# Expert routing in a two-layer transformer kernel: counting by two products and a scan, scatters dealt by the length of the products, three steps reordered

**Profile.** How to read it: one execution, slowest core, us unless ns; L and a number is a source line. 1 busy time by engine, 2 the same in 40 slices (tenths; PEclk the granted TensorE clock), 3 DMA queues, 4 the chain that set the end, 5 groups by cost and what they waited for, 6 DMA issues and landing times. The chain is left out here.

```text
span 530.5 us, 9594 instructions
## 1 busy us (share of the span) xinstructions
PE 484.4 (91%) x3186; PEld 397.9 (75%) x3186; DVE 285.6 (54%) x649; ACT 201.3 (38%) x448; POOL 231.8 (44%) x306
## 2 busy tenths in 40 slices
PE   3799999878979999598999999999998899899897
PEld 3577776556767777376999999999987577676686
DVE  3588985632053222134545545545526779998643
ACT  2365775356530011100332332332322356665550
POOL 2403444034331657412997553333324566753340
PEclk9899999989989999799999999999999899999899
DMA  8998300020000222399912333222028300000004
GB/s 300 370 423 274 13 1 1 1 80 2 0 0 12 84 75 105 105 327 334 268 35 71 107 94 92 74 70 81 33 71 254 112 2 0 1 2 1 2 20 140
DMA packets 48896, 53.52 MB, mean 101 GB/s; under 512 B 15281, under 2 KB 43250, under 8 KB 48594
## 3 DMA queue, kind: packets, MB, share of 16 engines
q1 hardware_dynamic: 34066, 22.49, 15.4%
q0 software_dynamic: 7424, 19.67, 11.0%
q10 hardware_dynamic: 7360, 10.75, 6.4%
HBM read 35.78 MB, written 17.12 MB: 100 GB/s over the span
## 5 line engine op out<-in xcount | busy, mean ns | idle before, releaser
L136 POOL TENSOR_TENSOR rstd<-var,mhalf 128x2 f32<-128x2 f32 x32 | 22.3, 696 | 104.9 <-DVE var L129 104.9
L1225 PE MATMUL banks<-w_hi,xgT_hi 128*128 x156 | 54.8, 352 | 1.7 <-ACT xgT_hi L876 1.6
L1053 ACT ACTIVATE hg<-banks 128x352 f32<-128x352 f32 x39 | 18.1, 464 | 96.8 <-PE banks L1229 87.0
L451 DVE TENSOR_REDUCE mx<-banks 128x16 f32<-128x1024 f32 x32 | 39.0, 1220 | 29.0 <-PE banks L295 28.8
L1398 DVE TENSOR_TENSOR hgT_lo<-banks,hgT_hi 128x256 fp32r<-128x256 f32 x78 | 24.1, 351 | 56.0 <-ACT hgT_hi L1060 54.6
L1226 PE MATMUL banks<-wd,xgT_hi 128*128 x156 | 50.4, 324 | 0.0
L1165 PE MATMUL banks<-sdn,big 128*128 128x256 f32 x192 | 47.9, 395 | 0.0
L1165 PEld LDWEIGHTS banks<-sdn,big 128*128 128x128 f32 x192 | 34.3, 191 | 12.9 <-issue 9.3
L295 PE MATMUL banks<-kvb,qT 64*128 64x256 f32 x256 | 36.7, 404 | 7.9 <-DVE ps L454 3.7
L147 ACT ACTIVATE xn<-x,shift,rstd 128x256 f32<-128x256 f32 x64 | 35.0, 602 | 20.2 <-POOL shift L138 19.9
L957 POOL DMA_INDIRECT expert_rows_in<-xn,slot x32 | 31.3, 978 | 22.3 <-PE banks L1165 9.4
(11 more groups left out here) (229 smaller groups left out, 1144.5 us busy)
## 6 DMA issues: line engine op xcount, KB each, us to landing
w_hi<-in_egu POOLq DMA_DIRECT2D x2, 2816.0 KB, 21.5
expert_rows_in<-zeros SPq DMA_DIRECT2D x1, 5304.0 KB, 41.0
xn<-expert_rows_in SPq DMA_DIRECT2D x39, 128.0 KB
y_all<-choices_out SPq DMA_DIRECT2D x16, 256.0 KB, 4.9
wd<-in_egu ACTq DMA_DIRECT2D x8, 352.0 KB, 9.7
wd<-in_egu ACTq DMA_DIRECT2D x4, 704.0 KB, 13.0
out_x<-x SPq DMA_DIRECT2D x8, 256.0 KB, 2.1
x<-in_x ACTq DMA_DIRECT2D x2, 768.0 KB, 10.0
```

The source lines that it names most:

```text
L451: nc.vector.tensor_reduce(mx, heads(psS), AX.X, ALU.max).then_inc(max_done.sem, 1)
L1225: nc.tensor.matmul(to, xgT_hi[:, c, k, :], hi, start=(k == 0), stop=False)
```

**Timings so far.**

| what | before |
| --- | --- |
| time, median of 3 (lowest to highest) | 535.63 us (532.56 to 537.88) |
| profiled execution: time, span | 532.23 us, 530.5 us |
| mean granted TensorE clock | 0.977 of full speed |
| busy: PE, PEld, DVE, ACT, POOL | 484.4, 397.9, 285.6, 201.3, 231.8 us |
| PE busy, 146 to 159 us of the span | 9.18 of 13 us, granted clock 0.87 |
| PE busy, 212 to 225 us of the span | 6.76 of 13 us, granted clock 0.74 |
| scatters (POOL, L957) | 32 instructions, 31.3 us busy, from 170.24 us to 220.89 us of the span |

**Computes.**

```python
def _L0_ffn_ref(x, gate_w, experts_gate_up, experts_down, shared_gate_w, shared_up_w, shared_down_w, shared_expert_gate_w):
    x_flat = x.reshape(Bx * Tx, H)                      # 2048 rows of 256
    scores = jax.nn.softmax(x_flat @ gate_w.T, axis=-1) # 8 experts
    _, topk_ids = jax.lax.top_k(scores, 2)
    w = scores * jax.nn.one_hot(topk_ids, E).sum(axis=1)
    gu = jnp.einsum('nh,eih->nei', x_flat, experts_gate_up)
    g, u = (gu[..., :I], gu[..., I:])                   # I = 352
    out = jnp.einsum('nei,ehi->neh', jax.nn.silu(g) * u, experts_down)
    out = jnp.einsum('neh,ne->nh', out, w)
    shared = jax.nn.silu(x_flat @ shared_gate_w.T) * (x_flat @ shared_up_w.T) @ shared_down_w.T  # inner size 704
    return out + jax.nn.sigmoid(x_flat @ shared_expert_gate_w.T) * shared

x = x + _L0_xattn_ref(_layernorm(x), ctx, ctx, ...)
x = x + _L0_ffn_ref(_layernorm(x), ...)
x = x + _L1_xattn_ref(_layernorm(x), ctx, ctx, ...)
x = x + _L1_ffn_ref(_layernorm(x), ...)
```

**Patch.** Six things are done. The sixteen broadcast products that add up earlier tiles' choices are replaced by one product with ones (`totals`, every tile's count by expert) and a running sum on VectorE over tiles (`inc`, restarted at each expert by zeros in `step`); one product with the triangle gives the rank inside a tile. The counting products stand behind the first quarter of the first down product. The scatters' semaphores are picked by an estimated length of each product (6 or 11) over the list up to the tenth quarter of down. The slots are handed to GpSimd ahead of the blocks' experts, which get a semaphore of their own. On ScalarE, silu and the copy of a step come before the normalising of later rows, and the softmax's exponentials one step earlier; on VectorE the statistics of rows 3 come earlier. The first turning of expert rows moves into the last down product.

```diff
--- before.py
+++ after.py
@@ -774,8 +774,13 @@
         cmp_n = spare[:, 0:E * NT].rearrange("p (e t) -> p e t", e=E)
         cmp_b = spare[:, E * NT:E * NT + NE * E].rearrange("p (c e) -> p c e", e=E)
         be_f = sb("be_f", [P, NE])
+        inc, step = [mem["xn"][:, 0, 0, n * E * NT:(n + 1) * E * NT].rearrange("p (e t) -> p e t", e=E) for n in range(2)]
+        step_made = sem("step_made")
+        rank = psum[6][:, 0:NT * E].rearrange("p (t e) -> p t e", e=E)
+        totals = psum[6][:, NT * E:2 * NT * E].rearrange("p (e t) -> p e t", e=E)
         be = sb("be", [1, NE], I32)
         one8 = sb("one8", [P, E])
+        block_known = sem("block_known")
         cst, rt, ex_done, masked, ranked, routed, scattered = (
             sem("cst"), sem("rt"), sem("ex_done"), sem("masked"), sem("ranked"), sem("routed"), sem("scattered"))
         g_ready, u_ready, silu_done, h_done, d_ready, sh_added = (
@@ -938,22 +943,38 @@
                                         act_s[rows, n % 2, :], ALU.mult).then_inc(h_done, 1)
 
             rstd2(3)
+            wait(pool, events["xt_ready"], NU)
+            nc.gpsimd.memset(step[:, :, :], 1.0).then_inc(step_made, 1)
             rstd2(4)
+            pool.wait_ge(step_made, 1)
+            nc.gpsimd.memset(step[:, :, 0:1], 0.0).then_inc(step_made, 1)
             for n in range(2 * KS):
                 hidden(n)
                 if n + 5 < NU:
                     rstd2(n + 5)
-            pool.wait_ge(routed, 1)
+            halves = lambda first, end: [(s, n, 6) for u in range(first, end) for s, n in ((g_ready, u + 1), (u_ready, ups(u + 1)))
+                                         if s is g_ready or u % KS < KS - 1]
+            downs = lambda first, end: [(d_ready, n, 11) for n in range(first, end)]
+            products = downs(1, 5) + halves(2 * KS, 2 * KS + 2) + downs(5, 9) + halves(2 * KS + 2, 4 * KS) + downs(9, 11)
+            length = sum(w for _, _, w in products)
+
+            def product_of(n):
+
+                reached = 0
+                for s, count, w in products:
+                    if reached * 2 * NT >= n * length:
+                        return s, count
+                    reached += w
+                return products[-1][0:2]
+
+            pool.wait_ge(masked, 1)
             pool.wait_ge(rows_zeroed, 32)
-
-            halves = lambda first, end: [(s, n) for u in range(first, end) for s, n in ((g_ready, u + 1), (u_ready, ups(u + 1)))]
-            products = ([(d_ready, 3), (d_ready, 4)] + halves(2 * KS, 2 * KS + 2) + [(d_ready, n) for n in range(5, 9)]
-                        + halves(2 * KS + 2, 3 * KS + 4))
             for j in range(2):
                 nc.gpsimd.tensor_copy(xn2w[:, :, D:D + 2], tag[:, j, :, :]).then_inc(w_placed, 1)
                 pool.wait_ge(w_placed, j + 2)
+                pool.wait_ge(routed, 1)
                 for t in range(NT):
-                    pool.wait_ge(*products[(j * NT + t) * len(products) // (2 * NT)])
+                    pool.wait_ge(*product_of(j * NT + t))
                     pool.indirect_dma_start(xg_dram[:, :], bass.IndirectOffsetOnAxis(ap=slot[:, j, t:t + 1], axis=0),
                                             xn2w[:, t, :], None, bounds_check=SLOTS - 1).then_inc(scattered, 16)
                 pool.wait_ge(scattered, 16 * NT * (j + 1))
@@ -1025,12 +1046,13 @@
                 wait(act, u_ready, ups(n + 1))
                 nc.scalar.activation(up_s[0:SR[n % KS], n % 2, :], bank[rows, :], ACT.Copy).then_inc(u_copied, 1)
 
-            normalise2(3)
             for n in range(2 * KS):
+                silu(n)
+                copy_up(n)
+                if n == 0:
+                    normalise2(3)
                 if n + 4 < NU:
                     normalise2(n + 4)
-                silu(n)
-                copy_up(n)
                 if 3 <= n + 2 < NU:
                     copy_turned(n + 2)
                 if n in LOGITS_AT:
@@ -1038,7 +1060,7 @@
                     act.wait_ge(lgT_ready, g + 1)
                     wait(act, lg_ready, g - 1)
                     nc.scalar.activation(lgT[g % 2], psum[6][0:EP, :], ACT.Copy).then_inc(lgT_copied, 1)
-                if n == LOGITS_AT[-1] + 2:
+                if n == LOGITS_AT[-1] + 1:
 
                     act.wait_ge(rt, 2)
                     nc.scalar.activation(hot["p"][:, :, :], hot["p"][:, :, :], ACT.Exp).then_inc(ex_done, 1)
@@ -1153,7 +1175,15 @@
                                                mem["ident"][0:EP, 0:EP])
                 last.then_inc(lg_ready, 1)
 
-            def down(g):
+            def rank_choices():
+
+                pe.wait_ge(masked, 1)
+                pe.wait_ge(cst, 9)
+                nc.tensor.matmul(rank, before[:, :], hot["mask"][:, :, :], start=True, stop=True)
+                nc.tensor.matmul(totals, ones[:, :], hot["mask"][:, :, :].rearrange("p t e -> p e t"), start=True,
+                                 stop=True).then_inc(ranked, 1)
+
+            def down(g, between=None):
                 if g < 2:
                     wait(pe, h_done, KS * g + KS)
                 else:
@@ -1166,6 +1196,8 @@
                                                     hT[0:SR[j], (g + 1) % 2, j, (2 * c + t) * P:(2 * c + t + 1) * P],
                                                     sdn[0:SR[j], j, :], start=(j == 0), stop=(j == KS - 1))
                         last.then_inc(d_ready, 1)
+                        if between is not None and between[0] == 2 * c + t:
+                            between[1]()
 
             turn2(3)
             for n in range(2, 2 * KS):
@@ -1179,18 +1211,7 @@
                     logits(LOGITS_AT.index(n))
 
 
-            rank = psum[6][:, 0:(NT + 1) * E].rearrange("p (t e) -> p t e", e=E)
-            pe.wait_ge(masked, 1)
-            pe.wait_ge(cst, 9)
-            for t in range(NT):
-                nc.tensor.matmul(rank[:, t + 1:NT + 1, :], ones[:, :],
-                                 hot["mask"][:, t:t + 1, :].to_broadcast([P, NT - t, E]),
-                                 start=(t == 0), stop=False, skip_group_check=True)
-            nc.tensor.matmul(rank[:, 0:1, :], before[:, :], hot["mask"][:, 0:1, :], start=False, stop=False,
-                             skip_group_check=True)
-            nc.tensor.matmul(rank[:, 1:NT, :], before[:, :], hot["mask"][:, 1:NT, :], start=False, stop=True,
-                             skip_group_check=True).then_inc(ranked, 1)
-            down(0)
+            down(0, (0, rank_choices))
             for n in range(2 * KS, 2 * KS + 2):
                 up(n)
             down(1)
@@ -1198,14 +1219,15 @@
                 up(n)
             down(2)
             pe.wait_ge(silu_done, 4 * KS)
-            transpose_rows(0)
-            down(3)
+            down(3, (1, lambda: transpose_rows(0)))
 
 
             pe.wait_ge(w_hi_in, 16 * KD)
             pe.wait_ge(h2_done, 2 * KS)
             NR = 4
             expert_of = [[pe.alloc_register(f"expert{c}_{n}") for n in range(NR)] for c in range(2)]
+
+            pe.wait_ge(block_known, 1)
 
             def load_experts(b):
 
@@ -1334,27 +1356,28 @@
                          tag[:, 1, :, 0], hot["hot2"][:, :, :], col["kmax"][:, :]), [P, NT, E], -2.0)
             v.tensor_tensor(hot["mask"][:, :, :], hot["hot1"][:, :, :], hot["hot2"][:, :, :], ALU.add).then_inc(masked, 1)
             dve.wait_ge(ranked, 1)
-            rank = psum[6][:, 0:(NT + 1) * E].rearrange("p (t e) -> p t e", e=E)
-            link(v.tensor_copy(cnt[:, 0, :], rank[:, NT, :]))
-
-            link(v.tensor_tensor(cmp_n[:, :, :], cnt[:, 0, :].unsqueeze(2).to_broadcast([P, E, NT]),
+            flat = lambda a: a.rearrange("p e t -> p (e t)")
+            dve.wait_ge(step_made, 2)
+            link(v.tensor_tensor_scan(flat(inc[:, :, :]), flat(step[:, :, :]), flat(totals), 0.0, ALU.mult, ALU.add))
+            link(v.tensor_tensor(cmp_n[:, :, :], inc[:, :, NT - 1:NT].to_broadcast([P, E, NT]),
                                  thr[:, :].unsqueeze(1).to_broadcast([P, E, NT]), ALU.is_gt))
             link(v.tensor_reduce(cnt[:, 1, :], cmp_n[:, :, :], AX.X, ALU.add))
+            link(v.tensor_tensor(inc[:, :, :], inc[:, :, :], totals, ALU.subtract))
             link(v.tensor_tensor_scan(cnt[:, 2, :], one8[:, :], cnt[:, 1, :], 0.0, ALU.mult, ALU.add))
             link(v.tensor_tensor(cnt[:, 3, :], cnt[:, 2, :], cnt[:, 1, :], ALU.subtract))
-            link(v.tensor_scalar(cnt[:, 3, :], cnt[:, 3, :], float(P), None, ALU.mult))
-            link(v.tensor_tensor(hot["slots"][:, :, :], rank[:, 0:NT, :],
-                                 cnt[:, 3, :].unsqueeze(1).to_broadcast([P, NT, E]), ALU.add))
+            link(v.scalar_tensor_tensor(inc[:, :, :], cnt[:, 3, :].unsqueeze(2).to_broadcast([P, E, NT]), float(P),
+                                        inc[:, :, :], ALU.mult, ALU.add))
+            link(v.tensor_tensor(hot["slots"][:, :, :], rank, inc[:, :, :].rearrange("p e t -> p t e"), ALU.add))
```

(6 more changed lines are left out.)

**Predicted.** TensorE was taken to set the touched stage's pace, idle nearly all in a few waits. Gains 5 + 3.8 + 3 + 6 = 18 us, some 2 us back: 535.6 - 18 + 2 = 520 us, range 510 to 530.

**Outcome.** Change in run time: -3.4%.

| | before | after |
| --- | --- | --- |
| median (lowest to highest) | 534.1 us (530.72 to 537.88) | 516.77 us (512.01 to 518.58) |
| ratio, 95% interval | | 0.966 [0.956, 0.976] |
| profiled execution: time, span | 532.23, 530.5 us | 518.32, 516.2 us |
| mean granted TensorE clock | 0.977 | 0.980 |

What follows compares the result with a forecast made beforehand.

Steps and rivals of the forecast that it cites:

- The count, 5 us: In the first down product: sixteen broadcast products, 5.37 us, go and two of about 0.46 us replace them; about 5 us gained.
- the wait for the mask, 3.8 us: After the first two groups: a quarter of down (3 us) ahead of the count and earlier softmax cover TensorE's 3.8 us wait.
- The start of the shared products, 3.0 us: At the shared products' start: silu and the copy before normalising other rows close TensorE's 3.0 us wait for pw.
- The stall of 6.2 us on a hidden product: In the shared products: TensorE waits 6.2 us for VectorE's hidden product; scatters dealt further apart remove it, 6 us gained.
- What may come back, 2 us: Ahead of the experts: scatters end under the third down product, GpSimd fetches down weights later; some 2 us lost again.
- The slower rival: In the shared products: spread scatters meet more VectorE products, three 6.2 us stalls, late down weights; 542 us, slower 0.04.

**Why the prediction was right, and which of its reasons was not.**

The forecast was 520 us, in 510 to 530; 516.77 us came. The main cause of the gain is the count: with the count alone put into the kernel before (two products and a running sum, placed behind the first quarter of a down product, slots handed on early, softmax one step earlier) the kernel took 518.25 us. Its control, the kernel before with only TensorE's two waits on a block's expert written as constants, as all experiment kernels have them, took 532.58 us.

- *The count, 5 us, and the wait for the mask, 3.8 us.* Right. From the end of the second group to the end of the first down product TensorE took 21.5 us before and 12.6 us after: 8.9 us less, in the profiled executions, where the two terms add up to 8.8. The sum was too small for executions in which the clock stayed down longer behind the wait for the mask: in the control the same stage took 26.2 us, so that 13.6 us were to be had.
- *The start of the shared products, 3.0 us.* Right for its stage: that wait closed, and the stage became 3.6 us shorter, in all kernels with the new order of silu and in none without it. What of it reaches the end no run shows alone: the kernel with the count alone and the kernel after with the old dealing put back differ by this order and by where the first expert rows are turned, and took 518.25 and 516.05 us.
- *The stall of 6.2 us on a hidden product, put down to scatters issued back to back.* This step failed. The forecast let the new dealing (which product's semaphore holds back each scatter) take it away. It is gone after the change, and 8.2 us with it (50.2 to 42.0 us for that stage, clock included). But it is gone too in the kernel after with the old dealing put back, in the kernel before with the count alone, which also keeps the old dealing, and in the control, where no instruction of this stage differs from the kernel before: in all three, sixteen scatters go one each 1.28 us and no hidden product is waited for. So back-to-back scatters do not make the stall, and the dealing is not what took it away. What made it in the profiled execution before was not found; GpSimd too stood 2.83 us there for an event that the profile calls remote. Nor is it known whether the other executions of before had it, since one was profiled; the control without it takes nearly the same time, ratio 0.9974 [0.9941, 1.0008].
- *What may come back, 2 us, because late scatters delay the experts' down weights.* The place was right, the wait was not, and the size was off: from the start of the third down product to the first expert product it took 24.2 us before and 31.5 us after, 7.3 us lost. TensorE stands 5.2 us for the first expert rows, which the forecast did not name, and the half of down behind it takes 8.04 in place of 5.94 us. The last three scatters go while the experts' weights load, and take 7.3 us to land in place of 2.5. The down weights are the wait behind that one: it shows where the rows come in time, 6.1 us in the kernel after with the dealing's list ended at the last gate product, and so earlier. This is why the stall's going was worth so little: in the control the stage with the stall is 8.2 us shorter and this one 9.3 us longer.
- *The slower rival*, scatters that stall VectorE wherever they meet it, is refuted by the same runs: no profiled execution but that of the kernel before shows such a stall.

Behind these terms lies a chain that the forecast did not price: first scatter, 32 scatters, landing, fetch. With the old dealing the first expert rows are turned 62 to 64 us after the first scatter: 173.4 to 236.4 us in the control, 159.3 to 221.4 us with the count alone, 156.5 to 220.1 us with the old dealing put back into the kernel after. TensorE waits for them in all three. Measured from the last scatter the distance is 14 to 17 us, in these three (220.6, 206.5 and 203.7 us) and wherever else TensorE waits for the rows, so what pays is what brings the last scatter forward. In the old dealing the last one follows the first by 47.2 us each time. The count brought both forward by 14.1 us, and its kernel became 14.3 us faster. The new dealing alone brought the last one forward by 3.4 us (220.6 to 217.2 us), since its list begins at the first quarter of down in place of the third, and the rows by 5.1 us (231.2 us): 527.89 us against 532.58. On top of the count it spreads the scatters over a longer time, the first at 155.7 and the last at 209.8 us, and its gain there is not separable from nothing.

Bringing the last scatter forward stops paying where the next chain ends. Ending the dealing's list early in the kernel after, to get the rows in time, gained nothing: 514.03 against 512.51 us for the kernel after with constants. The wait for rows went, and TensorE waited 6.1 us for VectorE, which sat 8.10 us behind the experts' down weights. GpSimd loads those only after the last scatter has landed, yet they come at nearly the same time whether that scatter is early or late: VectorE's work on them starts 126.9 us after attention's last output product in the kernel after, 127.1 us with the early end, 128.1 us with the old dealing put back. With the early end the load is issued at 210.0 in place of 217.2 us, and its transfers of 640 and 480 KB take 17.9 and 23.7 in place of 12.8 and 15.2 us to land.

So that the total came out near the forecast is in part luck. The stall and its return were to bring 6 - 2 = 4 us, and brought 8.2 - 7.3 = 0.9 us; the 6 us were credited to a dealing that does not take the stall away. Against that, the wait for the mask cost more clock in the control's execution than in the one profiled before, so that the count was worth 13.6 us there in place of 8.8; by the medians 17.3 us came where 15.6 were forecast, while the two profiled spans show 14.3. That the usual execution of the kernel before is like the control in this is likely and not shown: its executions had mean granted clocks of 0.967 to 0.981, the profiled one 0.977, the control's 0.971.

**What to carry to other kernels.**

A wait that is removed is worth only the distance to the next chain that ends at the same place; read that distance before the wait is priced in full. Here the wait for expert rows, 14 to 17 us behind the last scatter, stood behind the stall, and the wait for down weights behind that. A stall that one profile shows should be tested by a control that leaves the suspected part as it is: here the stall was absent in such a control, and the time stayed. Work that starts a long chain on another engine (slots for scatters) is worth moving ahead even where its own engine has time; here that is argued, for the earlier slots were run only together with the rest of the count.

**What the runs showed of the hardware.**

The same wait of 3.82 us was followed by a short fall of TensorE's clock in one execution and by a long one in another (and in a third, of the kernel with the new dealing alone, by a long one again). The windows of the kernel before, from 153 us on, and those of the control with constants (us, busy of PE, PEld, DVE, ACT and POOL with instructions, granted clock, DMA share, GB/s):

```profile
153.00:158.00 5.00, 3.40 (x17) 3.40 (x17) 1.45 (x4) 0.00 (x0) 0.43 (x1) 0.67 0.00 0
158.00:163.00 5.00, 5.00 (x33) 4.36 (x32) 2.14 (x10) 0.00 (x0) 0.00 (x0) 0.99 0.01 3
```

```profile
153.00:158.00 5.00, 4.96 (x24) 4.97 (x24) 0.00 (x0) 0.00 (x0) 0.00 (x0) 0.50 0.00 0
158.00:163.00 5.00, 5.00 (x19) 4.57 (x20) 1.65 (x8) 0.00 (x0) 0.00 (x0) 0.50 0.02 3
163.00:168.00 5.00, 5.00 (x16) 3.31 (x15) 2.57 (x9) 0.00 (x0) 0.21 (x1) 0.68 0.00 0
```

In the second, 0.50 is the lower level of 1.2 GHz; there it is held from 153 to about 166 us with TensorE busy, and the stage takes 26.2 in place of 21.5 us.

A scatter's row on POOL says nothing of when its data lands. The DMA view of the kernel after (issues, median us to landing), from 188 to 206 us, and then from 204 to 226 us, where the experts' weights load and 349 GB/s are moved in the mean:

```profile
expert_rows_in<-xn,slot POOLq DMA_INDIRECT x12, 2.5
```

```profile
expert_rows_in<-xn,slot POOLq DMA_INDIRECT x3, 7.3
```

All these scatters have rows of 0.97 or 0.98 us on POOL. The Trainium skill, "Perfetto Trace Analysis", section "DMA Instruction — SWDGE (GPSIMD)", says that such a row ends when the last descriptor is written and not when the data has moved; the trace agrees, 0.97 us against 2.5 and 7.3.
